# Transformer layer on one core: the order of the last stages' vector and pool work, and a split up projection

### What is the reference?

```python
def reference(x, wq, wk, wv, wo, W_base, b_base, W_gate, W_thr, b_thr, A_w, B_w):
    # x: (2, 512, 512) float32; 32 query heads, 8 key/value heads of 128; window of 128
    x = x + attn(layernorm(x), wq, wk, wv, wo)
    x = x + ffn(layernorm(x), W_base, b_base, W_gate, W_thr, b_thr, A_w, B_w)
    return x

def attn(x, wq, wk, wv, wo):
    q, k, v = x @ wq, x @ wk, x @ wv          # split into heads
    q, k = rope(q), rope(k)
    scores = q @ k.T * 128 ** -0.5             # 4 query heads share a key head
    scores = where((j <= i) & (j > i - 128), scores, -inf)
    return softmax(scores) @ v @ wo

def ffn(x, W_base, b_base, W_gate, W_thr, b_thr, A_w, B_w):
    base = x @ W_base.T + b_base
    gate = softmax(x @ W_gate.T)               # 8 experts
    thr = sigmoid(x @ W_thr + b_thr) * 0.125
    w = max(gate - thr, 0)                     # then divided by its sum (1 if that is 0)
    h = einsum('nd,erd->ner', x, A_w)          # rank 16 for each expert: 128 columns
    moe = einsum('ner,ne,eor->no', h, w, B_w) * 2.0
    return base + moe
```

### What was edited?

Four things are changed. In the loop over the slots, VectorE's `merge` (the minima of the scores) stands ahead of `normalise_y` and `y_low`. GpSimd's `add_bias` stands behind `own_parts` and the probabilities, ahead of `block_rstd`. LoRA's up projection becomes three products of split operands in place of one float32 product: the up weights are split by ScalarE (`up_split`) and GpSimd (`up_low`), the transposed hidden by ScalarE (`lora_copy`) and VectorE (`lora_low`), into places of the transposed probabilities. The two instructions that make `own_keys` stand behind the fifth tick's weights, not ahead of the first low part of a key weight.

```diff
@@ -195,7 +195,7 @@
         bl_sb = after_heads[:, 2, :]
         lora_rows = after_heads[:, 3, :]
         lora_h = lora_rows.rearrange("p (a b) -> p a b", a=QB)
-        lora_hT = rope_sin[:, :].rearrange("p (a b) -> p a b", a=QB)
+        hT_hi, hT_lo, up_hi, up_lo = zT_hi, zT_lo, own_hi, own_lo
 
         def bank_of(n):
             return item_bank[n % 4 if n + 1 < len(ITEMS) else 1]
...
@@ -639,10 +642,9 @@
 
             def lora(b):
                 if b == 0:
-                    pe.wait_ge(up_in, 16)
+                    pe.wait_ge(up_lo_ready, 1)
                 pe.wait_ge(loraT_ready, b // QB + 1)
-                nc.tensor.matmul(ffn_bank[b][:, :], lora_hT[:, b % QB, :], bl_sb, start=False,
-                                 stop=True).then_inc(ffn_done, 1)
+                three(ffn_bank[b][:, :], (hT_hi[:, tok(b % QB)], hT_lo[:, tok(b % QB)]), (up_hi, up_lo), False, True)                    .then_inc(ffn_done, 1)
 
             pe.wait_ge(constant_set, 2)
             for _ in range(12):
@@ -807,10 +809,15 @@
                 act.wait_ge(logits_ready, t + 1)
                 nc.scalar.activation(gexp[:, :, :], logit[:, :, :], ACT.Exp).then_inc(gexp_done, 1)
 
+            def up_split():
+                act.wait_ge(up_in, 16)
+                act.wait_ge(pv_done, SLOTS)
+                copy(up_hi, bl_sb).then_inc(up_hi_ready, 1)
+
             def lora_copy(t):
                 act.wait_ge(loraT_done, t + 1)
                 wait(act, ffn_done, QB * t)
-                copy(lora_hT, tl_bank[:, :].rearrange("p (a b) -> p a b", a=QB)).then_inc(loraT_ready, 1)
+                copy(hT_hi, tl_bank[:, :]).then_inc(hT_hi_ready, 1)
 
             x_split(0)
             weight_split(0)
@@ -857,6 +864,7 @@
                     swap(s + 1)
                 if LAG <= s < SLOTS + LAG:
                     normalise(s - LAG)
+            up_split()
             y_split(6)
             y_split(7)
             lora_copy(0)
@@ -937,6 +945,10 @@
                 pool.wait_ge(vd_hi_ready, u + 1)
                 nc.gpsimd.tensor_tensor(vd_sb[:, u % 2, 1, :, :], v_diff[:, 0, :, :], f32(vd_sb[:, u % 2, 0, :, :]),
                                         ALU.subtract).then_inc(vd_lo_ready, 1)
+
+            def up_low():
+                pool.wait_ge(up_hi_ready, 1)
+                nc.gpsimd.tensor_tensor(up_lo, bl_sb, f32(up_hi), ALU.subtract).then_inc(up_lo_ready, 1)
 
             def add_bias(b):
                 if b == 0:
@@ -956,22 +968,21 @@
             for b in range(5, BLOCKS):
                 block_rstd(b, b + 1)
             pool.wait_ge(rope_tables_in, 16 * 2)
-            pool.wait_ge(own_masks_in, 16)
-            nc.gpsimd.tensor_scalar(own_keys[:, :], own_keys[:, :], 0.0, None, ALU.is_equal).then_inc(own_keys_step, 1)
-            pool.wait_ge(own_keys_step, 1)
-            pool.wait_ge(eye_in, 16)
-            nc.gpsimd.tensor_tensor(own_keys[:, :], own_keys[:, :], eye_sb[:, :], ALU.add).then_inc(own_keys_step, 1)
-            pool.wait_ge(own_keys_step, 2)
             for n in range(TICKS):
                 for at in weights_at(n):
                     weight_low(at)
+                if n == QB:
+                    pool.wait_ge(own_masks_in, 16)
+                    nc.gpsimd.tensor_scalar(own_keys[:, :], own_keys[:, :], 0.0, None, ALU.is_equal).then_inc(own_keys_step, 1)
+                    pool.wait_ge(own_keys_step, 1)
+                    pool.wait_ge(eye_in, 16)
+                    nc.gpsimd.tensor_tensor(own_keys[:, :], own_keys[:, :], eye_sb[:, :], ALU.add).then_inc(own_keys_step, 1)
+                    pool.wait_ge(own_keys_step, 2)
                 scale_item(n)
                 if n == FIRST_HEAD:
                     q_scale(0)
 
             for s in range(SLOTS + TAIL):
-                if s >= SLOTS - 1:
-                    add_bias(s - SLOTS + 1)
                 if 4 <= s < SLOTS + 4 and s % QB:
                     own_parts(s - 4)
                 if s:
@@ -989,9 +1000,12 @@
                     v_difference(unit_of(s))
                 if s % PER_GROUP == 0 and 0 < s <= SLOTS:
                     vd_low(s // PER_GROUP - 1)
+                if s >= SLOTS - 1:
+                    add_bias(s - SLOTS + 1)
                 if s - 5 >= LAST_R:
                     b = s - 5 - LAST_R
                     block_rstd(b, BLOCKS + b + 1)
+            up_low()
             for b in range(BLOCKS - 2, BLOCKS):
                 add_bias(b)
 
@@ -1149,6 +1163,10 @@
                               down_cols(k)[:, :, 0:ER].rearrange("p a (e r) -> p a e r", e=EXPERTS),
                               gate[:, at, :].unsqueeze(3).to_broadcast([P, n, EXPERTS, RANK]), ALU.mult)
                 last.then_inc(lora_scaled, 1)
+
+            def lora_low(t):
+                dve.wait_ge(hT_hi_ready, t + 1)
+                TT(hT_lo, tl_bank[:, :], f32(hT_hi), ALU.subtract).then_inc(loraT_ready, 1)
 
             def finish(b):
                 dve.wait_ge(ffn_done, b + 1)
@@ -1200,13 +1218,13 @@
                 if s:
                     for n in items_at(TICKS + s - 1):
                         take_item(n)
+                if LAG <= s < SLOTS + LAG:
+                    merge(s - LAG, 0)
+                    merge(s - LAG, 1)
                 if s - 6 >= LAST_R:
                     normalise_y(s - 6 - LAST_R)
                 if SLOTS - 1 <= s:
                     y_low(s - SLOTS + 1)
-                if LAG <= s < SLOTS + LAG:
-                    merge(s - LAG, 0)
-                    merge(s - LAG, 1)
                 if LAG <= s < SLOTS + LAG:
                     inverse(s - LAG)
                 if s + 1 < SLOTS:
@@ -1225,12 +1243,15 @@
                     block_moments(s - 5 - LAST_R)
             normalise_y(BLOCKS - 1)
             y_low(6)
+            lora_low(0)
             y_low(7)
             finish(0)
             finish(1)
             finish(2)
             gates(1)
-            for b in range(3, BLOCKS):
+            finish(3)
+            lora_low(1)
+            for b in range(QB, BLOCKS):
                 finish(b)
 
 
```

More of the change, by code:

```diff
@@ L316, in layer_kernel @@
         loraT_done = sem("loraT_done")
+        hT_hi_ready = sem("hT_hi_ready")
         loraT_ready = sem("loraT_ready")
+        up_hi_ready = sem("up_hi_ready")
+        up_lo_ready = sem("up_lo_ready")
         ffn_done = sem("ffn_done")
```

### What does the profiler show before the change?

The page is one execution under the profiler, slowest core; times in us unless marked ns, Lnnn a source line. Parts: engine busy times, 40 slices in busy tenths (PEclk is TensorE's granted clock), DMA queues, the critical chain, the costliest instruction groups (busy, mean ns, idle before and its releaser), DMA issues.

```text
span 674.4 us, 10282 instructions
## 1 busy us (share of the span) xinstructions
PE 661.1 (98%) x3312; PEld 556.6 (83%) x3312; DVE 398.3 (59%) x861; ACT 406.2 (60%) x1265; POOL 461.2 (68%) x436
## 2 busy tenths in 40 slices
PE   8999999999999999999999999999999999988997
PEld 7788888888888888888888888888888888877775
DVE  6665535555556565655555565656566655678751
ACT  3446535766666676667676766666777666565410
POOL 5578834868686868686858686868797776766410
PEclk9999999999999999999999999999999999999999
DMA  7557554311121212121121202120213111000012
GB/s 268 176 179 241 192 190 158 106 48 63 48 63 47 64 48 72 54 63 59 52 79 33 79 31 79 33 79 32 94 52 105 58 49 48 20 2 1 0 48 78
DMA packets 40181, 53.79 MB, mean 80 GB/s; under 512 B 3392, under 2 KB 20544, under 8 KB 40128
## 3 DMA queue, kind: packets, MB, share of 16 engines
q1 hardware_dynamic: 40128, 53.13, 24.4%
HBM read 38.44 MB, written 14.68 MB: 79 GB/s over the span
## 4 chain that ended last, share of the span: by engine, by line
PE 92%; DVE 3%; POOL 2%; ACT 2%; issue 0%; POOLq 0%; DVEq 0%
PE sc L540 9%; PE pj L452 9%; PE ob L453 9%; PE ob L452 9%; PE ob L454 9%; PE pj L454 9%; PE pj L453 9%; PE pv L452 5%; PE pv L454 5%; PE pv L453 5%; PE tl L552 4%; PE tu L453 1%; PE tu L452 1%; PE tu L454 1%; PE tl L452 1%; PE tl L453 1%
## 5 line engine op out<-in xcount | busy, mean ns | idle before, releaser
L763 ACT ACTIVATE probs<-sc,row_min 128x32 f32<-128x32 f32 (+1 forms) x352 | 114.3, 342 | 67.4 <-DVE row_min L1079 67.4
L905 POOL TENSOR_TENSOR probs<-probs,inv_sum 128x256 f32<-128x256 f32 x64 | 39.3, 615 | 120.6 <-DVE inv_sum L1086 120.5
L452 PE MATMUL pj<-xT_hi,wq_hi 128*128 128x512 f32 x256 | 106.6, 416 | 0.0
L454 PE MATMUL pj<-xT_hi,wq_lo 128*128 128x512 f32 x256 | 100.2, 391 | 0.0
L453 PE MATMUL pj<-xT_lo,wq_hi 128*128 128x512 f32 x256 | 99.9, 390 | 0.0
L899 POOL TENSOR_TENSOR rope_sin<-rope_sin,sin_sb 128x512 f32<-128x512 f32 x64 | 83.3, 1302 | 23.8 <-ACT rope_sin L701 23.8
L701 ACT ACTIVATE oT<-pv 128x512 fp32r<-128x512 f32 x64 | 38.1, 596 | 99.5 <-PE pv L454 99.4
L701 ACT ACTIVATE rope_sin<-pj 64x512 f32<-64x512 f32 x128 | 76.0, 594 | 7.0 <-PE pj L454 4.8
L1055 DVE TENSOR_TENSOR pj<-pj,cos_sb 128x512 f32<-128x512 f32 x64 | 44.8, 700 | 57.4 <-ACT rope_sin L701 57.4
L452 PE MATMUL ob<-wo_hi,oT 128*128 128x512 f32 x192 | 75.2, 392 | 1.0 <-DVE oT L1094 1.0
L454 PE MATMUL ob<-wo_hi,oT 128*128 128x512 f32 x192 | 74.8, 389 | 0.0
(11 more groups left out here) (238 smaller groups left out, 1604.1 us busy)
## 6 DMA issues: line engine op xcount, KB each, us to landing
raw<-in_wq SPq DMA_DIRECT2D x32, 256.0 KB, 2.6
v_sb<-values SPq DMA_DIRECT2D x32, 256.0 KB, 3.6
raw<-in_wo SPq DMA_DIRECT2D x32, 256.0 KB, 2.7
values<-pT SPq DMA_DIRECT2D x10, 512.0 KB, 4.8
keys<-k_stage SPq DMA_DIRECT2D x16, 256.0 KB, 2.5
k_sb<-keys SPq DMA_DIRECT2D x16, 256.0 KB, 3.0
values<-stage SPq DMA_DIRECT2D x6, 512.0 KB, 3.6
resid<-in_x SPq DMA_DIRECT2D x8, 256.0 KB, 5.5
```

What stands on the lines that cost most here:

```text
L452: nc.tensor.matmul(dst, lhs[0], rhs[0], start=start, stop=False)
L454: return nc.tensor.matmul(dst, lhs[1], rhs[0], start=False, stop=stop)
L763: last = nc.scalar.activation(to, of, ACT.Exp, bias=low, scale=-1.0, accum_out=row_sum[:, i, m, n:n + 1])
```

### How fast was the old version?

| what | value |
|---|---|
| time, median of 3 runs | 676.5 us (675.44 to 676.64) |
| the profiled execution's own time | 676.15 us |
| its span | 674.4 us |
| TensorE (PE) busy | 661.1 us, 98% of the span |
| VectorE (DVE) busy | 398.3 us, 59% |
| ScalarE (ACT) busy | 406.2 us, 60% |
| GpSimd (POOL) busy | 461.2 us, 68% |
| granted TensorE clock | full speed in every slice of the span |

### What happened to the run time?

The kernel now needs 1.2% less time.

The changed kernel took 667.88 us (667.70 to 668.19, 4 runs) beside 676.53 us for the kernel before: 8.65 us less, a ratio of 0.9883 (95% interval 0.9868 to 0.9898). Measured again later, it took 667.71 us beside 675.45 us, 0.9886 (0.9871 to 0.9901). The profiled execution after took 667.93 us, with a span of 666.1 us. TensorE was busy for 657.9 us of it, 99% of the span, 3.2 us less than before.

What follows compares the result with a forecast made beforehand. The prediction took TensorE, busy for 98% of the span, to bound the kernel. Gains of 1.2 + 4.5 + 1.4 = 7.1 us were to take 676.5 to 669.4 us, range 667.5 to 671.6.

Steps and rivals of the forecast that it cites:

- the sum of 7.1 us: Whole kernel: 1.2 us at the start, 4.5 in the last turns and 1.4 in the up projection, saved together.
- TensorE waits in two stretches only: Whole span: TensorE's waits lie near 24 us and from about 595 to 633 us; the long middle has none.
- the minima ahead of the normalisation of y: Last turns, VectorE: removes waits of 2.4 us for probabilities and 1.0 us for the output's low part.
- The step that failed: Last turns: waits of 4.8 us together, about 0.3 us expected to stay, so 4.5 us gained.
- Bias behind the own parts: Last turns, GpSimd: the bias ahead of the own parts accounts for 1.4 us of TensorE's waits.
- Three products for LoRA: Up projection: 0.69 us for three split products against 0.86 for one float32 product; eight blocks save about 1.4 us.
- The splits: Up projection: the added splits of the operands should hide behind the down products.
- Masks behind the first key weights: Start: TensorE's 1.2 us wait before its first key product goes, and the gain carries to the end.
- The feared loss: Last six turns: y arrives 1.29 us late each, 7.7 us more, giving 681.6 us; chance of slower 0.03.

### Why the prediction held, and where its sum was off

The prediction was 669.4 us, from 667.5 to 671.6; 667.88 us was measured, so the direction and the range were right, and the sum of 7.1 us was 1.5 us short of the 8.65 measured. Its reading that TensorE waits in two stretches only, near 24 us and from about 595 to 633 us, left out 2.9 us of waits in the first 16 us; the change does not touch them (3.7 us after), and the sum does not use them.

**Main cause: the minima ahead of the normalisation of y.** In the last turns TensorE waited for a chain that ran through VectorE: scores, minima, exponentials, inverse sums, probabilities. Ahead of the minima stood the normalisation of y and its low part, some 2 us, which nothing needed so early. With this order alone put back the kernel took 673.97 us, 6.3 us more than the changed kernel, and the last turns took 50.87 us, as long as before the change (50.73) and 6.03 us longer than after it (44.84). With the minima moved and only the bias put back they took 46.12 us, so this move alone brings 4.61 us of the 5.89 that the last turns gained.

**The step that failed is the size of this term.** The prediction took the wait rows of TensorE for these turns, 2.4 us for probabilities, 1.0 for the output's low part and 1.4 for the own parts, 4.8 together, and left 0.3 of them standing: 4.5 us. The two traces show 5.89. First, it left out a wait of the same view and the same turns, 0.6 us for VectorE's rotated queries; with VectorE's old order put back this wait came back. Second, a wait row undercounts its stall. The scores of turn 63 show it, first in the kernel before, then in the changed one (start, duration, engine, line, operation, idle time ahead):

```profile
594.08 0.60 PE L552 MATMUL tl<-eye_sb,probs 128*128 128x128 f32 x4
595.23 1.16 PE L540 MATMUL sc<-k_sb,rot 128*128 128x128 f32 x8 [0.56 <-DVE rot L1064]
```

```profile
592.96 0.60 PE L555 MATMUL tl<-eye_sb,probs 128*128 128x128 f32 x4
593.40 1.06 PE L543 MATMUL sc<-k_sb,rot 128*128 128x128 f32 x8
```

1.15 us lie between the starts before and 0.44 after: 0.71 us were lost where the row says 0.56, since a product that need not wait starts 0.16 us before the one ahead has ended (as the trace gives that end). Taken the same way, from the row ahead of the stalled product in both traces, the four other stalls that are gone after the change each lost 0.16 or 0.17 us more than their rows say. In us:

| TensorE's waits in the last turns for | rows before | rows after | gained from start to start |
|---|---|---|---|
| probabilities (three before, one after) | 2.4 | 0.2 | 2.55 |
| own parts (two before) | 1.4 | none | 1.76 |
| the output's low part (one each) | 1.0 | 0.4 | 0.64 |
| rotated queries (one before) | 0.6 | none | 0.71 |
| all else, in steps of at most 0.1 | | | 0.23 |

So for probabilities and output together the forecast of 3.1 us nearly held (3.19); what it missed is the rotated queries, 0.71, the own parts, 0.36 more than their row, and the small steps.

**Bias behind the own parts: the size held, its independence did not.** The prediction added 1.4 us for it. With the bias put back alone the kernel took 669.32 us, 1.6 us more than the changed kernel, and the last turns 1.28 us more. But with the minima put back and the bias left in its new place, nothing was gained over the kernel before in these turns (50.87 us against 50.73): 1.27 us of bias ahead of the reciprocal root held up the normalisation of y by 0.97 us in a turn, and the minima behind it. So the move pays only together with the other.

**Three products for LoRA: right.** One float32 product took 0.85 us for a block, three split ones 0.68, over eight blocks 1.4 us; with the float32 product put back the kernel took 669.29 us, 1.6 us more. The splits cost TensorE nothing, as forecast. The Trainium skill says in "FP8 and Floating Point Precision", section "TensorE Precision Notes", that a true float32 product is four passes through the array; the trace agrees roughly, with 0.85 us for the float32 product against 0.23 for one product of split parts, a factor of 3.7.

**Masks behind the first key weights: right for the profiled execution, not for every one.** The prediction named GpSimd and not VectorE as the cause of 1.2 us of wait near 24 us, and expected the wait to go and the gain to carry to the end. Between the two profiled executions it did (1.30 us between the same two products). But with the masks put back alone the kernel took 668.16 us, not clear of the changed kernel by the interval, and in its trace the first key product did not wait at all. What had been late was the landing of the masks' transfer, 4.1 us after its issue before and 2.4 us there. With that transfer made to land at 24.0 us the wait came back, 2.66 us, and the time rose to 672.29 us, 4.6 us above the changed kernel, of which 1.6 came with a fall of the granted clock behind the wait. The change takes the start's dependence on this landing away: its own profiled execution had a landing of 3.9 us and no wait. That this term came out at its full size is partly luck of the landing: beside the kernel before at 675.45 us, and not 676.53, the changed kernel gained 7.7 us and not 8.65. Why a landing is early or late stays open.

**The feared loss did not come.** The strongest way to slower was that y, normalised later, would hold up its transposes in six turns, for 7.7 us. In the changed kernel a normalisation starts at 609.41 us and ends at 610.79, and its transposes start at 612.95 without a wait: it fits beside the exponentials.

### What carries over to other kernels?

When a busy engine waits for a chain through another one, put the chain's link first on that engine and move what is needed later behind it, beside the wait that the chain brings anyway; then look at what stands behind each moved instruction on every engine, since here one move was worth nothing without the other. Price a removed stall by the starts on both sides of it, not by its wait row alone, and add up all the waits of the stretch. And before a wait in one trace is booked as a gain, see whether it hangs on a transfer's landing, which another execution may not repeat.

### What did the runs show of the hardware?

- A transfer of 64 KB, issued at the same place of the program at 18 us, landed 3.9 to 4.1 us after its issue in three profiled executions (before, after, and the changed kernel with one float32 up projection again) and 2.3 to 2.4 us after it in the five others; both kinds occurred on one chip. No run here shows why.
- TensorE's granted clock fell after one idle stretch of 2.61 us, which followed dense work at the full clock: from 26.70 to 30.10 us it was 0.53 and products came 0.42 us apart, and from 30.10 to 34.00 us it was 0.97. After an idle stretch of 1.25 us at the same place in the kernel before the products came 0.23 us apart again, at a granted clock of 1.00. The Trainium skill names the two levels, 1.2 and 2.4 GHz, in "TensorE: Matmul & The Clock Gate", section "What's actually happening"; the rows agree as far as their ratio goes, near one half.
- VectorE's normalisation of 128x512 values took 0.55 us in a stretch where GpSimd stood still and 1.51 us beside GpSimd's own parts, in the same execution (with the minima put back):

```profile
604.93 0.55 DVE L1119 TENSOR_SCALAR q_even<-resid,moments,rstd 128x512 f32<-128x512 f32 x1
...
613.04 1.30 POOL L921 TENSOR_TENSOR pT<-pT,own_keys 128x512 fp32r<-128x512 f32 x1
613.11 1.51 DVE L1119 TENSOR_SCALAR stage<-resid,moments,rstd 128x512 f32<-128x512 f32 x1 [0.97 <-POOL rstd L892]
```

The Trainium skill says in "GPSIMD Engine Reference", section "Specifications", that GpSimd shares its interfaces to the on-chip memory (SBUF) with VectorE, and that they contend when VectorE's instruction runs in a 2-port mode or has two inputs there. The rows show the slowing; whether this instruction is of that kind no run here shows.
